# One exponential tile in 32 of each attention unit made on VectorE instead of ScalarE

### Which function is being tuned?

```python
q = (x @ Wq).reshape(b, n, 2 * H, D).transpose(0, 2, 1, 3) * D ** (-0.5)   # H = 8, D = 8, n = 2048
k = (x @ Wk).reshape(b, n, 2 * H, D).transpose(0, 2, 1, 3)
v = (x @ Wv).reshape(b, n, H, 2 * D).transpose(0, 2, 1, 3)
scores = jnp.einsum('bhqd,bhkd->bhqk', q, k)
attn = jax.nn.softmax(scores, axis=-1).reshape(b, H, 2, n, n)
w_diff = attn[:, :, 0] - lam * attn[:, :, 1]
o = jnp.einsum('bhqk,bhkd->bhqd', w_diff, v)
# layer norm of o over its 16 columns, then @ Wo; ternary FFN, a second attention-like layer and
# a mixture of 32 experts follow, each with a residual
```

### What was edited?

In the first half of each unit the scores of the last key tile (15) are made second in order, and VectorE makes their 1024 exponentials: it copies the scores out of PSUM, splits each into a power of two (in the exponent bits) and a rest, and evaluates a series of degree five by Horner's rule. That is ten operations on [128 x 1024] f32 (one clamp, four to split, four of `horner`, one `put`), laced between the evacuation, `variance` and `normalise` of the half before. ScalarE makes 31 of the 32 tiles of a unit. The queries are scaled so that both paths read the same scores, and ScalarE scales them back in its activation. The `totals` go two behind each of two `values`. VectorE's loops over heads are written out.

```diff
+VEC_EVERY = 2
+VEC_HALVES = (0,)
 SAFE = 64.0
+KAPPA = 17.0 / 64.0
+LN2 = 0.6931471805599453
+Q_SCALE = D ** -0.5 / LN2 * KAPPA
+E_SCALE = LN2 / KAPPA
+ROUND = 1.5 * 2.0 ** 23 + 127.0
+SERIES = (1.0000001192092896, 2.609494209289551, 3.4046552181243896, 2.9617831707000732, 1.943744421005249)
...
-                    act.mul(parts[Q][:, c % 2, 0, :], ps_q[c % 2][:], D ** -0.5).then_inc(q_high, 1)
+                    act.mul(parts[Q][:, c % 2, 0, :], ps_q[c % 2][:], Q_SCALE).then_inc(q_high, 1)
...
+            VEC_KT = KT - 1
+
+            def by_vector(half):
+                return half % VEC_EVERY in VEC_HALVES
+
+            vec_before = [sum(by_vector(g) for g in range(half)) for half in range(HALVES + 1)]
+
+            def order(half):
+
+                return [0, VEC_KT] + list(range(1, VEC_KT)) if by_vector(half) else list(range(KT))
+
+            def group(half, kt):
+
+                return KT * half + order(half).index(kt)
+
+            def exp_index(half, kt):
+
+                return KT * half - vec_before[half] + kt
...
-                    n, x = group_of(4 * v + 3)
-                    pe.wait_ge(exp_done[n % BUFS], n // BUFS + 1)
+                    for kt in (2 * kp, 2 * kp + 1):
+                        if kt == VEC_KT and by_vector(half):
+                            pe.wait_ge(vec_done, vec_before[half] + 1)
+                        else:
+                            n = group(half, kt)
+                            pe.wait_ge(exp_done[n % BUFS], n // BUFS + 1)
                     for j in range(4):
                         kt, i = 2 * kp + j // 2, j % 2
-                        n, x = group_of(4 * v + j)
-                        mm = pe.matmul(ps_o[VW * j:VW * (j + 1), r, :], vts[:, hp, kt, :], prob[:, n % RING, x, :],
+                        if kt == VEC_KT and by_vector(half):
+                            weights = vec_prob[:, vec_before[half] % 2, i, :]
+                        else:
+                            weights = prob[:, exp_index(half, kt) % RING, i, :]
+                        mm = pe.matmul(ps_o[VW * j:VW * (j + 1), r, :], vts[:, hp, kt, :], weights,
                                        start=(kp == 0), stop=(kp == KP - 1))
...
-                    half, part = (v - KP - 1) // KP, (v - KP - 1) % KP
+                    half, part = (v - KP - 1) // KP, 2 * ((v - KP - 1) % KP)
                     if half >= 0 and part < 4:
                         totals(half, part)
+                        totals(half, part + 1)
+
+                def last_group(v):
+                    half, kp = v // KP, v % KP
+                    return max(group(half, 2 * kp), group(half, 2 * kp + 1)) if half < HALVES else HALVES * KT
 
                 pe.wait_ge(from_one, 1)
                 v = 0
-                for n in range(B * NU * GROUPS_U):
-                    scores(n)
-                    while group_of(4 * v + 3)[0] <= n - LAG:
-                        values_and_totals(v)
-                        v += 1
-                while v < HALVES * KP + 5:
+                for half in range(HALVES):
+                    for kt in order(half):
+                        scores(half, kt)
+                        while last_group(v) <= group(half, kt) - LAG:
+                            values_and_totals(v)
+                            v += 1
+                while v < HALVES * KP + 3:
                     values_and_totals(v)
                     v += 1
...
+                def exps(half, kt):
+
+                    n, m = group(half, kt), exp_index(half, kt)
+                    if m >= RING:
+                        g, k = (half, kt - RING) if kt >= RING else (half - 1, KT - by_vector(half - 1) + kt - RING)
+                        used = KP * g + k // 2
                         act.wait_ge(pv_done[used % 4], ONE + used // 4 + 1)
-                    act.wait_ge(scores_ready[buf], n // BUFS + 1)
-                    act.activation(prob[:, n % RING, 0:WIDTHS[g], :].rearrange("p a n -> p (a n)"),
-                                   ps_s[:, buf * WIDE:buf * WIDE + WIDTHS[g], :].rearrange("p a n -> p (a n)"),
-                                   ACT.Exp).then_inc(exp_done[buf], 1)
+                    act.wait_ge(scores_ready[n % BUFS], n // BUFS + 1)
+                    act.activation(prob[:, m % RING, :, :].rearrange("p a n -> p (a n)"),
+                                   ps_s[:, 2 * (n % BUFS):2 * (n % BUFS) + 2, :].rearrange("p a n -> p (a n)"),
+                                   ACT.Exp, scale=E_SCALE).then_inc(exp_done[n % BUFS], 1)
...
+                for half in range(HALVES):
+                    for kt in range(KT - by_vector(half)):
+                        exps(half, kt)
...
+                def take(half):
+
+                    n = group(half, VEC_KT)
+                    buf = n % BUFS
+                    dve.wait_ge(scores_ready[buf], n // BUFS + 1)
+                    dve.tensor_scalar(rest_2[:], ps_s[:, 2 * buf:2 * buf + 2, :].rearrange("p a n -> p (a n)"),
+                                      -126.0 * KAPPA, None, ALU.max).then_inc(exp_done[buf], 1)
+                    dve.wait_ge(exp_done[buf], n // BUFS + 1)
+
+                def split():
+
+                    vc(dve.tensor_scalar(power[:], rest_2[:], 1.0 / KAPPA, ROUND, ALU.mult, ALU.add))
+                    vc(dve.tensor_scalar(series[:], power[:], ROUND, KAPPA, ALU.subtract, ALU.mult))
+                    vc(dve.tensor_tensor(rest_2[:], rest_2[:], series[:], ALU.subtract))
+                    vc(dve.tensor_scalar(power[:].bitcast(I32), power[:].bitcast(I32), 23, None, ALU.logical_shift_left))
+
+                def horner(k):
+
+                    vc(dve.scalar_tensor_tensor(series[:], rest_2[:] if k == 4 else series[:], SERIES[k], rest_2[:],
+                                                ALU.add, ALU.mult))
+
+                def put(half):
+
+                    dve.scalar_tensor_tensor(vec_prob[:, vec_before[half] % 2, :, :].rearrange("p a n -> p (a n)"), series[:],
+                                             SERIES[0], power[:], ALU.add, ALU.mult).then_inc(vec_done, 1)
+
+                def half_unit(half):
+
+                    if half == HALVES:
+                        evacuate(half - 1)
+                        variance(half - 1)
+                        normalise(half - 1)
+                    elif by_vector(half):
+                        take(half)
+                        if half:
+                            evacuate(half - 1)
+                        split()
+                        horner(4)
+                        horner(3)
+                        if half:
+                            variance(half - 1)
+                        horner(2)
+                        if half:
+                            normalise(half - 1)
+                        horner(1)
+                        put(half)
+                    elif half:
+                        evacuate(half - 1)
+                        variance(half - 1)
+                        normalise(half - 1)
```

More of the change, by code:

```diff
@@ L43 @@
 KT = 16
-WIDTHS = [2] * 32
-WIDE = 2
 BUFS = 3
@@ L276, in attention_layer @@
         vts = sbt("vts", [P, 2, KT, VW], F32)
-        prob = sbt("prob", [P, RING, WIDE, 512], F32)
+        prob = sbt("prob", [P, RING, 2, 512], F32)
+        vec_prob = sbt("vec_prob", [P, 2, 2, 512], F32)
+        power = sbt("power", [P, 1024], F32)
+        rest_2 = sbt("rest_2", [P, 1024], F32)
+        series = sbt("series", [P, 1024], F32)
         raw_w = sbt("raw_w", [P, 6 * KF, P], F32)
@@ L496, in remainder @@
                         dve.wait_ge(k_low, c - 1)
-                    dve.scalar_tensor_tensor(rest[Q][:, c % 2, :], ps_q[c % 2][:], D ** -0.5, parts[Q][:, c % 2, 0, :],
+                    dve.scalar_tensor_tensor(rest[Q][:, c % 2, :], ps_q[c % 2][:], Q_SCALE, parts[Q][:, c % 2, 0, :],
                                              ALU.mult, ALU.subtract).then_inc(q_rest, 1)
@@ L675, in pt @@
                 return pctx.enter_context(nc.psum_tensor(name, shape, dt))
-            ps_s = pt("ps_s", [P, BUFS * WIDE, 512], F32)
+            ps_s = pt("ps_s", [P, BUFS * 2, 512], F32)
             ps_o = pt("ps_o", [P, 2, 512], F32)
@@ L695, in attention_layer @@
             from_one = sem("from_one")
+            vec_chain = sem("vec_chain")
+            vec_done = sem("vec_done")
             NU = 2 * H
-            GROUPS_U = len(WIDTHS)
-            FIRST = [sum(WIDTHS[:g]) for g in range(GROUPS_U)]
             HALVES = B * NU * 2
@@ L746, in _, with scores @@
             def _(pe):
-                def scores(n):
-                    U, g = n // GROUPS_U, n % GROUPS_U
+                def scores(half, kt):
+                    U, r, n = half // 2, half % 2, group(half, kt)
                     hd, qp, hp, buf = U // 2, U % 2, (U // 2) % 2, n % BUFS
-                    if g == 0:
+                    if n % (2 * KT) == 0:
                         pe.wait_ge(q_in[qp], Q_LOADS * (hd + 1))
@@ L756, in scores @@
```

(52 more changed lines are left out.)

### What did one profiled run look like?

How to read it: one execution, slowest core, us unless ns; L and a number is a source line. 1 busy time by engine, 2 the same in 40 slices (tenths; PEclk the granted TensorE clock), 3 DMA queues, 4 the chain that set the end, 5 groups by cost and what they waited for, 6 DMA issues and landing times. The chain is left out here.

```text
span 1683.2 us, 26269 instructions
## 1 busy us (share of the span) xinstructions
PE 1422.7 (85%) x9107; PEld 531.5 (32%) x9107; DVE 717.2 (43%) x1823; ACT 1348.7 (80%) x1565; POOL 464.6 (28%) x457
## 2 busy tenths in 40 slices
PE   5479999999999999999999997564555648999996
PEld 3212222222222222222222222443224523444442
DVE  6412111222212123222121122576855759888886
ACT  2489999999999999999999995563499625566664
POOL 6400000000000010000000001583633515666665
PEclk8789999999999999999999998896777759999998
DMA  3402000000000010000100002000000036565560
GB/s 86 130 26 54 19 19 11 24 18 8 21 18 21 9 24 19 10 20 19 23 6 24 18 6 80 1 1 1 0 0 0 1 67 149 120 136 123 119 130 21
DMA packets 75792, 66.63 MB, mean 40 GB/s; under 512 B 38134, under 2 KB 53238, under 8 KB 75286
## 3 DMA queue, kind: packets, MB, share of 16 engines
q1 hardware_dynamic: 74764, 64.52, 16.1%
q10 hardware_dynamic: 912, 0.57, 0.1%
HBM read 53.62 MB, written 9.31 MB: 37 GB/s over the span
## 5 line engine op out<-in xcount | busy, mean ns | idle before, releaser
L825 ACT ACTIVATE prob<-ps_s 128x1024 f32<-128x1024 f32 x1024 | 938.9, 1392 | 2.1 <-PE ps_s L760 2.1
L777 PE MATMUL ps_o<-prob,vts 128*32 128x512 f32 x4096 | 546.4, 605 | 0.8 <-ACT prob L825 0.8
L760 PE MATMUL ps_s<-qts,kts 64*128 64x512 bf16 x2048 | 354.7, 385 | 28.1 <-POOLq L964 4.4
L961 POOL TENSOR_TENSOR ors<-ovar,minus_half 128x4 f32<-128x4 f32 x64 | 64.6, 1009 | 878.5 <-DVE ovar L868 878.5
L848 DVE RECIPROCAL rec<-ps_o 128x8 f32<-128x8 f32 x64 | 13.2, 207 | 555.0 <-PE ps_o L791 555.0
L760 PEld LDWEIGHTS ps_s<-qts,kts 64*128 64x128 bf16 x2048 | 96.3, 93 | 338.2 <-ACT prob L825 302.7
L2137 POOL TENSOR_TENSOR d_all<-s_sb,d_all 128x512 f16<-128x512 f32 x136 | 165.1, 1216 | 128.0 <-ACT d_all L1703 128.0
L791 PEld LDWEIGHTS ps_o<-sel_sb,stack 128*128 128x128 f32 x512 | 75.9, 188 | 213.1 <-issue 211.3
L1770 ACT ACTIVATE s_sb<-py_w,g_scale 128x512 f32<-128x512 f32 x136 | 93.2, 686 | 58.2 <-PE py_w L1550 57.2
L1703 ACT CAST d_all<-s_sb 128x512 f16<-128x512 f32 x136 | 83.4, 613 | 63.2 <-DVE s_sb L2018 62.1
L777 PEld LDWEIGHTS ps_o<-prob,vts 128*32 128x32 f32 x4096 | 80.6, 108 | 143.4 <-issue 141.4
(11 more groups left out here) (299 smaller groups left out, 1661.4 us busy)
## 6 DMA issues: line engine op xcount, KB each, us to landing
d_all<-w_by_expert SPq DMA_DIRECT2D x64, 512.0 KB, 8.0
q_by_part<-q_parts SPq DMA_DIRECT2D x8, 384.0 KB, 2.7
k_by_part<-k_parts SPq DMA_DIRECT2D x8, 384.0 KB, 3.0
kts<-k_by_part SPq DMA_DIRECT2D x32, 96.0 KB
qts<-q_by_part SPq DMA_DIRECT2D x64, 48.0 KB
xs<-in_x SPq DMA_DIRECT2D x8, 256.0 KB, 5.6
kts<-k_by_part SPq DMA_DIRECT2D x32, 64.0 KB
qts<-q_by_part SPq DMA_DIRECT2D x64, 32.0 KB
```

The lines of the kernel that those rows point to most:

```text
L760: last = pe.matmul(ps_s[:, buf * WIDE + x, :], kts[rows, hp, kt * P:(kt + 1) * P], qts[rows, qp, r * 512:(r + 1) * 512], start=True, stop= ...
L777: mm = pe.matmul(ps_o[VW * j:VW * (j + 1), r, :], vts[:, hp, kt, :], prob[:, n % RING, x, :], start=(kp == 0), stop=(kp == KP - 1))
L825: act.activation(prob[:, n % RING, 0:WIDTHS[g], :].rearrange("p a n -> p (a n)"), ps_s[:, buf * WIDE:buf * WIDE + WIDTHS[g], :].rearrange( ...
L961: pool.tensor_tensor(ors[:], ovar[:], minus_half[:], ALU.pow).then_inc(ors_ready, 1)
```

### How fast was the old version?

| | before |
|---|---|
| time, median of 3 runs | 1685.01 us (1683.98 to 1685.37) |
| profiled execution | 1684.98 us, span 1683.2 us |
| TensorE matmul busy | 1422.7 us (85%) |
| ScalarE busy | 1348.7 us (80%) |
| VectorE busy | 717.2 us (43%) |
| from 110 to 600 us of the span | ScalarE 490.00, TensorE 478.06, VectorE 98.84 of 490.00 us, granted clock 1.00 |

### What was expected?

ScalarE's exponentials were taken as the bound, still so after the change at 28.4 against TensorE's 27.2 us a unit. The sum was 1685.0 - 29.3 + 4 = 1660 us, the 4 for late scores, with a range of 1654 to 1671 us.

### Did it help?

The kernel now needs 0.67% less time.

The kernel after takes 1672.16 us (median of 4 runs, 1670.99 to 1674.7) against 1684.51 us before (median of 4 runs too; the first three gave the 1685.01 us of the table of times before): a ratio of 0.9933, 95% interval 0.9921 to 0.9946. That is 12.4 us faster, where 25 had been forecast, and outside the range of 1654 to 1671 us.

A forecast was written before the change was run, and what follows sets the result against it.

The forecast's parts named there:

- 32 tiles of 0.917 us come off ScalarE, 29.3 us.: ScalarE's exponentials: 1024 tiles fill 938.9 us, so one costs 0.917 us and 32 fewer save 29.3 us.
- The chain ends 16.7 us after the half began and is asked for at 16.5.: VectorE's tile, first half: weights ready about 16.7 us in, TensorE asks at about 16.5 us, nearly on time.
- The need: TensorE asks for VectorE's weights 18 tiles in, at about 16.5 us after the half began.
- The two scored tiles ahead cover 1 us of lateness, and late scores cost 0.1 to 0.2 us a unit.: Scores ahead of ScalarE: two tiles cover roughly 1 us of lateness; late scores are charged 0.1 to 0.2 us a unit.
- Two totals behind one `values`, and the half of 15 tiles in which TensorE is nearly level with ScalarE, cost up to 5 us in all.: First half, 13.75 against 13.6 us; pairing costs TensorE 2.21 against 1.83 us; late scores cost up to 5 us.
- The way by which the change was feared to lose: VectorE's chain over 2 us late each unit outweighs 0.92 us saved; 2.1 us late gives about 1690 us; slower 0.06.

### Why was the prediction wrong?

The forecast was 1660 us, 25 us less than before; the measurement is 1672.16 us, 12.4 us less. The main cause is that the tile made by VectorE came too late in every unit but the first. TensorE runs in order and idled 0.56 us on average (0.58 in the unit looked at) before the `values` that read the tile, the scores behind them came late, and ScalarE with them. With one small multiplication moved so that VectorE didn't wait for GpSimd's root, all other work staying where it was, that wait was gone, and the kernel took 1658.24 us (the kernel before took 1683.74 beside it, a ratio of 0.9858 against the 0.9933 measured for the change). Below, "late starts" are the time by which the exponentials start later than at 0.903 us one behind the other, the pace of those that nothing holds, summed over all tiles: 14.1 us before, 34.4 us after, 21.3 us with that multiplication moved.

**32 tiles of 0.917 us come off ScalarE, 29.3 us.** Nearly right. Unheld exponentials start 0.903 us apart, so 28.9 us came off. The 0.917 held 14.1 us of late starts that the kernel before already had, behind its totals; the prediction took them for ScalarE's own time and so saw no sign of how little room TensorE left. The Trainium skill (ScalarE: Activation LUTs, Step-by-step: what each stage is for) gives 0.833 ns an element once the pipe is full, as an estimate 0.853 us for the 1024 elements alone; the measured pace is 0.05 us longer, and it decides.

**The chain ends 16.7 us after the half began and is asked for at 16.5.** Near in its total, in part by luck. The need was right: 16.5 us after the half's first scores. The chain ended at 16.9 (in the unit looked at, first scores at 496.36, the `values` free to start at 512.82, the tile ready at 513.26). Two errors nearly cancelled: the ten operations took 11.0 us with their waits where nothing stood between them (forecast 11.5), and the normalising of the half before made the chain 3.3 us longer (15.1 us against 11.8 with it put behind the tile; forecast 2.5), with no wait for GpSimd's root in its price. The root took 1.91 us in the 31 halves in which VectorE makes a tile and normalises the half before, and 1.01 us in the others, and VectorE idled 0.97 us for it. Where VectorE stood still meanwhile, the root was back at 1.01 us. In the trace the step starts first, at 508.45, and ends at 509.67; the root is issued at 508.62 and ends at 510.53, that is 0.86 us after the step. By the Trainium skill (SBUF — State Buffer, Who interferes with whom) an instruction of VectorE with two inputs in SBUF contends with one of GpSimd that reads SBUF, and the one that starts first holds the shared port to its end; the trace agrees.

**The two scored tiles ahead cover 1 us of lateness, and late scores cost 0.1 to 0.2 us a unit.** This is the step that failed: late starts grew by 0.63 us a unit. Of the 0.56 us that TensorE idled, ScalarE saw 0.36 us on average at its next late start, so the cover was 0.2 us; with the later tiles of the unit the late chain cost 0.42 us. The two tiles were scored ahead, but the scores of the next one stand behind the `values` that wait, 1.0 us, and then need 0.49 us of their own until ScalarE starts (514.40 to 514.89). The prediction did take 0.76 us off its cover for the paired totals. That left 0.24 us, near the measured figure, but by luck. The totals lie earlier in the half, and TensorE had caught up again: before it asked for the tile, the weight load of its scores at 511.11 waited 0.42 us for ScalarE. Nor did the prediction go on with the 0.24: it called the cover 1 us again where it priced a late chain. A chain 1.26 us longer by one more operation cost 1.26 us of late starts in most units: past the cover every us of chain costs a us in each unit.

**Two totals behind one `values`, and the half of 15 tiles in which TensorE is nearly level with ScalarE, cost up to 5 us in all.** A little low. With no VectorE tile but the totals paired, the late starts were 3.7 us above those of the kernel before. With the tile on time they were another 3.5 us higher, which falls to the half of 15 tiles: its third exponential starts 0.24 us late, and one behind the paired totals 0.12 us instead of 0.24. Together 7.2 us. Issuing the last values of the half before one tile later, to clear the way there, made it worse (33.2 us of late starts against 25.8 with VectorE's normalising behind the tile alone), so how that part comes about is not settled.

The sum as measured, in late starts: 13.1 us for the late chain, 3.7 for the pairing, 3.5 for the level half, 20.3 in all, against 28.9 us gained; 8.6 us are left. Another 3.7 us of the profiled execution came in stages that the change doesn't touch and that wander by as much on their own; that the time came within 1.2 us of the range was in part this luck. The way by which the change was feared to lose, a chain 2.1 us late and 1690 us, is the same mechanism; TensorE's wait was 0.56 us. With an operation more it was 1.85 us, and the time came out at 1720.09 us, above even that forecast, since the cover was a fifth of the 1 us assumed; in seven units of that run TensorE's granted clock also fell.

### What carries over to other kernels?

When work moves to an idle engine, draw its chain against the instruction that asks for it, and remember that an engine that runs in order also holds back everything queued behind its wait. Price small GpSimd operations in that chain with VectorE busy beside them, and put enough independent work between request and use; here one line moved was worth 13.1 us. Before taking tiles off the engine that looks like the bound, compare its unheld pace with its mean pace: the difference (0.903 and 0.917 us here) was time by which the engine feeding it came late, though the profile showed only 2.1 us of idle time on ScalarE.

### What was not expected of the hardware?

- GpSimd's root of 128x4 took 1.91 us beside a two-input VectorE operation of 1.22 us that had started 0.17 us earlier, and 1.01 us when VectorE was still. An operation of four columns a partition thus waits for one of 1024.
- With one operation more in the chain, TensorE waited 1.85 us on average for the tile, and at seven of these 31 waits its granted clock fell (0.54 in the 3 us behind one of 1.81 us). With VectorE's normalising behind the tile, the one wait of 2.28 us (for VectorE's copy of the scores) was followed by a clock of 0.51 over 3.5 us. With waits of 0.56 us on average (the kernel after) and 0.86 us (VectorE standing still for the root) it never fell there.
- ScalarE's mean duration of an exponential fell from 1392 to 1055 ns while the pace of unheld ones stayed at 0.903 us, so a long duration was no sign of a slow instruction. In the trace after, it is 1018 ns right behind a late start and grows by some 13 ns with each tile that isn't late, as if it counted how early the instruction stood ready. That isn't shown: without any VectorE tile the mean was 1106 ns, though the late starts were near those of the kernel before.
